# A two-layer graph network on one core: the prologue writes its rows and features once, and the shift moves into the first edge phase

## The chip, the cores and the metric

The kernel runs on 1 core of one Trainium2 chip. The metric is the device time of the program in microseconds (us), lower is better. The engines are TensorE (PE, its weight loads PEld), VectorE (DVE), ScalarE (ACT), GpSimd (POOL) and SyncE (SP); a letter q behind an engine's name is its instruction sequencer, which also issues DMAs.

## What is computed

The reference applies two graph layers with residuals to 6250 nodes of 96 features, over 106,250 edges sorted by destination. Cut to what matters here:

```python
h = maximum(layernorm(x), 0)
# layer 0, for every edge
edge_input = concatenate([h[src], edge_attr])
messages = gelu(edge_input @ mW1 + mb1) @ mW2 + mb2
gates = sigmoid(gelu(edge_input @ gW1 + gb1) @ gW2 + gb2)
aggregated = segment_sum(messages * gates, dst)
update = gelu(concatenate([h, aggregated]) @ uW1 + ub1) @ uW2 + ub2
x = x + layernorm(h + update) * ln_g + ln_b
h = maximum(layernorm(x), 0)
# layer 1: mean and maximum over neighbours, two batch norms, leaky relu
x = x + layer1(h, src, dst)
```

The term `ln_b` is the shift of this change: it is added to x once, at some time before layer 0's result is.

## The kernel before

Nodes are padded to 6656 and held as 52 tiles of 128, in 13 chunks of 4 tiles. Edges go in 208 groups of 4 tiles of 128. There are six stages, each a software pipeline written once per engine, with semaphores between the engines; a stage's body is called for each step s, and `step.item(lag)` is the chunk or group that is s minus lag. `walk` runs some steps unrolled, then a loop of the device (`Fori`), then the rest.

1. **Prologue** (functions `prepare`, `store0`). For each chunk DVE takes the moments of x (lines 911 and 915), POOL makes the inverse deviation `rstd` (463, 468), DVE the product `nmr` (919), ACT the normalized rows h into `h_tile` (579, four instructions), PE turns them (715), DVE copies the turned chunk into `h_chunk` (944), the rows into `h_nodes`, which lies in `self_feat` (945), and the chunk once more into `h_feat` (947); PE multiplies the chunk with the 96x192 weights (722), ACT evicts the product (587) into one of two slots of `table_rows`, which lie in `edge_work`, and SP stores it to `table0` in HBM (359). POOL adds the shift to the chunk of `x_nodes` (477), and at the end writes a row of ones into `h_feat` (482). DVE then makes the edge constants: `same` (953), which SP stores (365), the relative destinations, masks, and a cleared `sum_feat` (966).
2. **First edge phase** (`load0`, `gather0`, `edges0`). SP loads the indices (371) and the edge features (374) of a group, POOL gathers the 4 x 128 rows of `table0` by four indirect DMAs (495) into one of four slots of `rows`, PE adds them to the product of the edge features (754, 771), ACT takes two gelus (607, 610), DVE the logits (998), the weighted one-hot matrix (1017) and the sums (1026).
3. **Update**, the second table, 4. **second edge phase** (gathers at 543), 5. products and batch norm, 6. output.

Ahead of the first gather POOL waits for all table stores, for `same`, and for the group's indices. The gathers of a group then wait for its indices and for the slot's earlier rows:

```python
wait(pool, index_loaded[slot], (turn + 1) * 16)
wait(pool, rows_added, at - RING + 1)
```

On SP the program order is: x and weights, the four loads of edge data, the 13 table stores, the store of `same`, and only then the index loads of the first groups.

Of the kernel before, what the change touches and what calls it, by code (L numbers as in the profile page):

```python
# [29 lines left out]
P = 128  # L30
# [51 lines left out]

def wait(engine, sem, value):

    if not isinstance(value, int) or value > 0:
        engine.wait_ge(sem, value)


def hold(engine, passed):


    engine.sem_inc(passed, 1)


def gnn(nc, x, src_lanes, dst_lanes, dst_next_lanes, dst_ext, edge_attr_t,
        mW1, mb1, mW2, mb2, gW1, gb1, gW2, gb2, uW1, ub1, uW2, ub2, ln_g, ln_b,
        W_self1, W_neigh1, W_pool, b_pool, W_self2, W_neigh2, g1, beta1, g2, beta2, out):
    with ExitStack() as ctx:  # L98
# [28 lines left out]
        table_rows = edge_work[:, 0:2 * GROUP * ROW0].rearrange("p (s f) -> p s f", s=2)  # L127
# [100 lines left out]
        prep_kept = sem("prep_kept")  # L228
# [3 lines left out]
        prep_stored = sems("prep_stored", 2)  # L232
# [78 lines left out]
        staging = rows[:, :, :].rearrange("p a b -> p (a b)").bitcast(I32)  # L311
        row_dst = staging[:, 0:ET]
        row_prev = staging[:, ET:2 * ET]
        next_i = is_end[:, :].bitcast(I32)
        same = onehot[:, :, :, :].rearrange("p a b c -> p (a b c)")[:, 0:ET]
# [15 lines left out]
        def _(sp):  # L331
# [23 lines left out]
            def store0(step):  # L355
                if (c := step.item(3)):
                    at, slot, turn = c
                    wait(sp, prep_evac, at + 1)
                    sp.dma_start(tile_rows(table0)[:, bass.ds(at * 4, 4), :],
                                 table_rows[:, slot, :].rearrange("p (t f) -> p t f", f=ROW0))\  # L360
                      .then_inc(prep_stored[slot], 16)
            walk_nodes(sp, 3, store0)

            sp.wait_ge(same_made, 1)
            sp.dma_start(same_dst.rearrange("(p t) -> p t", p=P), same).then_inc(same_stored, 16)


# [8 lines left out]
            walk_edges(sp, 0, load0)  # L376
# [66 lines left out]
        def _(pool):  # L443
# [13 lines left out]
            def prepare(step):  # L457
# [12 lines left out]
                if (c := step.item(2)):  # L470
                    at, slot, turn = c
                    wait(pool, prep_h, at + 1)
                    if isinstance(at, int) and at == 0:
                        pool.wait_ge(table_weights_loaded, 16 * N_TABLE_WEIGHTS)
                    hold(pool, pool_passed)
# [9 lines left out]
            pool.wait_ge(prep_stored[0], 16 * ((NCH + 1) // 2))  # L485
            pool.wait_ge(prep_stored[1], 16 * (NCH // 2))
            pool.wait_ge(same_made, 1)
# [77 lines left out]
        def _(act):  # L565
            for to, of in ((w_table0[0:D, 0:D], mW1[0:D, :]), (w_table0[0:D, D:ROW0], gW1[0:D, :]),
                           (w_table0[D:D + 1, 0:D], as_row(mb1)), (w_table0[D:D + 1, D:ROW0], as_row(gb1)),
                           (shift_ln[:, :], ln_b.partition_broadcast(P))):
                act.dma_start(to, of).then_inc(table_weights_loaded, 16)


            def prepare(step):
                if (c := step.item(1)):
                    at, slot, turn = c
                    wait(act, prep_nmr, at + 1)
                    wait(act, prep_turned, at - 1)
                    wait(act, prep_kept, 2 * (at - 1))
                    for j in range(4):
                        last = nc.scalar.activation(h_tile[:, slot, j, :], x_nodes[:, bass.ds(at * 4 + j, 1), :]
                                                    .rearrange("p a f -> p (a f)"), ACT.Relu,  # L580
                                                    bias=nmr[:, slot, j:j + 1], scale=rstd[:, slot, j:j + 1])
                    last.then_inc(prep_h, 1)
                if (c := step.item(3)):
                    at, slot, turn = c
                    wait(act, prep_product, at + 1)
                    wait(act, prep_stored[slot], turn * 16)
                    nc.scalar.activation(table_rows[:, slot, :].rearrange("p (b f) -> p b f", b=2),
                                         ps[:, 2 + 2 * slot:4 + 2 * slot, 0:2 * ROW0], ACT.Copy).then_inc(prep_evac, 1)
# [634 lines left out]
```

## Time and profile before

| | |
|---|---|
| median of 3 runs | 2341.23 us (2336.71 to 2347.26) |
| the profiled execution: its time, its span | 2338.57 us, 2336.8 us |
| POOL busy | 1678.7 us (72%) |
| PE busy, DVE busy, ACT busy | 1651.3 us (71%), 1628.4 us (70%), 577.8 us (25%) |
| mean granted TensorE clock | 0.928 |
| prologue up to the first gather | 0 to 55.72 us |
| first edge phase, first to last gather | 55.7 to 1094.7 us |

Busy shares are means over stages with different limits; a stage is read by which wait ends last in it. The profiled execution lies inside the range of the three runs, 2.7 us under their median.

### The profile page before, as it was taken

The numbers are of one execution on the slowest core, as the hardware profiler recorded it, in microseconds if no ns is written. First come the engines' busy times: TensorE is split into PE (matmuls) and PEld (weight loads), VectorE is DVE, ScalarE is ACT, GpSimd is POOL, SyncE is SP. The second block draws the span as 40 slices with busy tenths as digits, with TensorE's granted clock in tenths as the row PEclk, the third lists the DMA queues.
The fourth block names the chain that finished last, engine by engine and source line by source line (L and its number), as shares of the span: only waits on it lengthen the run. The fifth ranks groups of instructions, "written<-read, shape, count | busy, mean of one in ns | idle before, by whom it ended". The sixth has DMA issues, their size and how long they took to land. (4 is left out here: it accounts for less than half of the span.)

```text
span 2336.8 us, 45163 instructions
## 1 busy us (share of the span) xinstructions
PE 1651.3 (71%) x8951; PEld 1227.9 (53%) x8951; DVE 1628.4 (70%) x6780; ACT 577.8 (25%) x1718; POOL 1678.7 (72%) x1794
## 2 busy tenths in 40 slices
PE   5777777777777777777877677666766667666665
PEld 4444444444444444444546566555655556556642
DVE  7666666666666666666667777777777777777767
ACT  5222222222222222222552122212212122222213
POOL 6777777777777777775557777777777777777733
PEclk9999999999999999999778888899899998998986
DMA  5333333333333333332134444444444444444421
GB/s 181 92 92 91 93 93 91 93 93 92 92 93 92 92 92 93 92 93 73 35 107 117 120 120 117 120 120 117 119 120 117 120 120 118 119 119 119 118 76 59
DMA packets 214453, 240.59 MB, mean 103 GB/s; under 512 B 97210, under 2 KB 165562, under 8 KB 214426
## 3 DMA queue, kind: packets, MB, share of 16 engines
q0 software_dynamic: 79872, 164.11, 26.8%
q1 hardware_dynamic: 134182, 76.07, 11.6%
q14 instruction: 19, 0.16, 0.0%
q8 instruction: 8, 0.13, 0.0%
q10 hardware_dynamic: 372, 0.12, 0.0%
HBM read 226.85 MB, written 13.26 MB: 103 GB/s over the span
## 5 line engine op out<-in xcount | busy, mean ns | idle before, releaser
L543 POOL DMA_INDIRECT rows<-table,indices x832 | 786.9, 946 | 266.4 <-issue 238.3
L495 POOL DMA_INDIRECT rows<-table,indices x832 | 786.8, 946 | 258.4 <-issue 257.8
L771 PE MATMUL ps<-rows,ident 128*128 128x384 f32 x832 | 325.5, 514 | 261.0 <-DMA rows<-table,indices 261.0
L670 ACT ACTIVATE ends<-ps,is_end 128x96 f32<-128x96 f32 x832 | 214.9, 341 | 822.1 <-PE ps L856 811.3
L1017 DVE TENSOR_SCALAR onehot<-ps,dst_rel,gate 128x128 f32<-128x128 f32 x832 | 336.5, 405 | 90.3 <-PE ps L764 86.1
L1117 DVE TENSOR_TENSOR_SCAN scanned<-stream,ps 96x512 f32<-96x512 f32 x208 | 252.3, 1213 | 154.5 <-PE ps L848 154.3
L1096 DVE TENSOR_SCALAR onehot<-ps,dst_rel 128x128 f32<-128x128 f32 x832 | 284.8, 343 | 88.7 <-PE ps L864 79.0
L848 PE MATMUL ps<-ident,rows 128*96 128x128 f32 x832 | 149.7, 309 | 272.1 <-DMA rows<-table,indices 271.2
L771 PEld LDWEIGHTS ps<-rows,ident 128*128 128x128 f32 x832 | 142.1, 190 | 361.2 <-DMA rows<-table,indices 304.8
L998 DVE CUSTOM_DVE_ANT_0 edge_work<-edge_work,ps 128x96 f32<-128x96 f32 x832 | 162.0, 250 | 225.2 <-ACT edge_work L607 225.2
L754 PE MATMUL ps<-w_edge,stream 128*128 128x384 f32 x832 | 303.9, 488 | 0.0
L840 PE MATMUL ps<-onehot,ends 128*96 128x128 f32 x1664 | 248.6, 297 | 46.8 <-ACT ends L670 43.1
L864 PE MATMUL ps<-onehot,rows 128*97 128x128 f32 x1664 | 263.5, 310 | 20.2 <-DVE onehot L1096 19.2
L607 ACT ACTIVATE edge_work<-ps 128x384 f32<-128x384 f32 x208 | 101.9, 490 | 672.6 <-PE ps L771 672.6
L848 PEld LDWEIGHTS ps<-ident,rows 128*96 128x96 f32 x832 | 92.0, 137 | 314.2 <-DMA rows<-table,indices 248.4
L840 PEld LDWEIGHTS ps<-onehot,ends 128*96 128x96 f32 x1664 | 212.7, 179 | 76.6 <-ACT ends L670 40.6
L864 PEld LDWEIGHTS ps<-onehot,rows 128*97 128x97 f32 x1664 | 228.8, 193 | 28.6 <-DVE sum_feat L1104 20.6
L764 PEld LDWEIGHTS ps<-onehot,edge_work 128*97 128x97 f32 x1664 | 205.7, 165 | 65.2 <-issue 36.0
L1026 DVE TENSOR_TENSOR sum_feat<-sum_feat,ps 97x128 f32 x832 | 230.2, 277 | 1.7 <-PE ps L764 0.7
L1110 DVE TENSOR_TENSOR max_feat<-max_feat,ps 96x128 f32 x832 | 229.8, 276 | 1.7 <-DVE max_feat L1110 1.1
L1104 DVE TENSOR_TENSOR sum_feat<-sum_feat,ps 97x128 f32 x832 | 227.9, 274 | 0.1
L764 PE MATMUL ps<-onehot,edge_work 128*97 128x128 f32 x1664 | 217.3, 274 | 3.9 <-DVE sum_feat L1026 2.8
(116 smaller groups left out, 1362.0 us busy)
## 6 DMA issues: line engine op xcount, KB each, us to landing
stream<-same_dst SPq DMA_DIRECT2D x208, 192.0 KB
rows<-table,indices POOLq DMA_INDIRECT x1664
stream<-in_edge_attr_t SPq DMA_DIRECT2D x208, 64.0 KB, 2.1
indices<-in_src_lanes SPq DMA_DIRECT2D x416, 2.0 KB, 1.6
table<-rows SPq DMA_DIRECT2D x13, 386.0 KB, 3.5
table<-edge_work SPq DMA_DIRECT2D x13, 384.0 KB, 2.5
stream<-inv_degree SPq DMA_DIRECT2D x13, 192.0 KB, 2.8
out<-x_nodes SPq DMA_DIRECT2D x13, 192.0 KB, 1.9
```

The costliest lines, as they stand in the source:

```text
L495: nc.gpsimd.indirect_dma_start(rows[:, slot, j * ROW0:(j + 1) * ROW0], None, table0[:, :], bass.IndirectOffsetOnAxis(ap=indices[:, slot, j ...
L543: nc.gpsimd.indirect_dma_start(rows[:, slot, j * ROW1:(j + 1) * ROW1], None, table1[:, :], bass.IndirectOffsetOnAxis(ap=indices[:, slot, j ...
L754: last = nc.tensor.matmul(ps[:, 2 * (slot % 2) + j, 0:2 * ROW0], stream[:, slot, 0:P], w_edge[:, 2 * j:2 * j + 2, :].rearrange("p t f -> p ...
L764: last = nc.tensor.matmul(ps[0:D + 1, 4 + slot % 2, j * P:(j + 1) * P], msg[:, slot % 2, j, :], onehot[:, slot % 2, j, :], start=True, sto ...
L771: last = nc.tensor.matmul(ps[:, 2 * (slot % 2) + j, 0:2 * ROW0], ident[:, :], rows[:, slot, 2 * j * ROW0:2 * (j + 1) * ROW0], start=False, ...
L840: last = nc.tensor.matmul(ps[0:D, 6 + slot % 2, j * P:(j + 1) * P], ends[:, slot % 2, j, :], onehot[:, slot, j, :], start=True, stop=True)
L848: last = nc.tensor.transpose(ps[0:D, slot % 2, j * P:(j + 1) * P], rows[:, slot, j * ROW1 + D + 1:(j + 1) * ROW1], ident[:, :])
L864: last = nc.tensor.matmul(ps[0:D + 1, 4 + slot % 2, j * P:(j + 1) * P], rows[:, slot, j * ROW1:j * ROW1 + D + 1], onehot[:, slot, j, :], s ...
L1017: last = nc.vector.tensor_scalar(onehot[:, slot % 2, j, :], columns_ps, dst_rel[:, bass.ds(at * GROUP + j, 1)], gate[:, slot % 2, j:j + 1] ...
L1026: nc.vector.tensor_tensor(window, window, ps[0:D + 1, 4 + slot % 2, j * P:(j + 1) * P], ALU.add)\
L1096: last = nc.vector.tensor_scalar(onehot[:, slot, j, :], columns_ps, dst_rel[:, bass.ds(at * GROUP + j, 1)], None, ALU.is_equal)
L1117: nc.vector.tensor_tensor_scan(scanned[:, slot % 2, :], stream[0:D, slot, :], ps[0:D, slot % 2, :], 0.0, ALU.mult, ALU.max).then_inc(scan_ ...
```

## The change

In the prologue, ACT writes h straight into `h_nodes`, PE turns it from there, and DVE copies the turned chunk straight into `h_feat`, from which PE multiplies; two of the three copies of a chunk are gone, as is POOL's shift. The evictions go to four slots in `rows` (the ring that the gathers fill later) in place of two in `edge_work`; the edge data that was staged in `rows` is staged in `onehot`. The ones in `h_feat` come by a DMA from ACT's queue in place of POOL's memset. SP issues the loads of the first four groups ahead of the table stores. POOL no longer waits for `same` before the first gather. PE's and DVE's prologue is unrolled (`walk_unrolled`). In the first edge phase DVE adds the shift to one tile of 128 nodes at every fourth group, with the shift held in PSUM. Two memsets of DVE move from the start to after `sum_feat` is cleared.

```diff
@@ storage
-        table_rows = edge_work[:, 0:2 * GROUP * ROW0].rearrange("p (s f) -> p s f", s=2)
+        table_rows = rows[:, :, 0:GROUP * ROW0]
...
-        prep_stored = sems("prep_stored", 2)
+        prep_stored = sems("prep_stored", RING)
...
-        staging = rows[:, :, :].rearrange("p a b -> p (a b)").bitcast(I32)
+        staging = onehot[:, :, :, :].rearrange("p a b c -> p (a b c)")
@@ SP
+            for at in range(RING):
+                load0(Step(0, at, RING, NG))
+
+            def store0(step):
...
-            walk_edges(sp, 0, load0)
+            walk(sp, NCH, 3, RING, 2 * RING, store0)
...
+            for at in range(RING, 2 * RING):
+                load0(Step(1, at - RING, RING, NG))
+            with sp.Fori(2, NG // RING) as turn:
+                for slot in range(RING):
+                    load0(Step(turn, slot, RING, NG))
@@ POOL
-                    chunk = x_nodes[:, bass.ds(at * 4, 4), :]
-                    nc.gpsimd.tensor_tensor(chunk, chunk, shift_ln[:, :].unsqueeze(1).to_broadcast([P, 4, D]), ALU.add)\
-                      .then_inc(prep_shifted, 1)
-            walk_nodes(pool, 2, prepare)
-
-            pool.wait_ge(prep_shifted, NCH)
-            nc.gpsimd.memset(h_feat[D:D + 1, :], 1.0).then_inc(biases_made, 1)
...
-            pool.wait_ge(same_made, 1)
+            walk_nodes(pool, 0, prepare)
+
+            for slot in range(RING):
+                pool.wait_ge(prep_stored[slot], 16 * -(-(NCH - slot) // RING))
@@ ACT
+            act.dma_start(h_feat[D:D + 1, :].rearrange("a (t p) -> a t p", p=P), ones[0:NT, :]).then_inc(biases_made, 16)
...
-                        last = nc.scalar.activation(h_tile[:, slot, j, :], x_nodes[:, bass.ds(at * 4 + j, 1), :]
+                        last = nc.scalar.activation(h_nodes[:, bass.ds(at * 4 + j, 1), :]
...
-            walk_nodes(act, 3, prepare)
+            walk(act, NCH, 3, RING, 2 * RING, prepare)
@@ DVE
-            nc.vector.memset(h_chunk[D:D + 1, :, :], 1.0).then_inc(cleared, 1)
-            nc.vector.memset(u_chunk[D:D + 1, :, :], 1.0).then_inc(cleared, 1)
...
-                    nc.vector.tensor_copy(h_chunk[0:D, slot, :], ps[0:D, slot, :]).then_inc(prep_copied, 1)
-                    nc.vector.tensor_copy(h_nodes[:, bass.ds(at * 4, 4), :], h_tile[:, slot, :, :]).then_inc(prep_kept, 1)
-                    wait(dve, prep_copied, at + 1)
-                    nc.vector.tensor_copy(h_feat[0:D, bass.ds(at * CHUNK, CHUNK)], h_chunk[0:D, slot, :])\
-                      .then_inc(prep_kept, 1)
-            walk_nodes(dve, 2, prepare)
+                    nc.vector.tensor_copy(h_feat[0:D, bass.ds(at * CHUNK, CHUNK)], ps[0:D, slot, :])\
+                      .then_inc(prep_copied, 1)
+            walk_unrolled(NCH, 2, 2, prepare)
...
             nc.vector.memset(sum_feat[:, :], 0.0).then_inc(sums_zero, 1)
+            nc.vector.memset(h_chunk[D:D + 1, :, :], 1.0).then_inc(cleared, 1)
+            nc.vector.memset(u_chunk[D:D + 1, :, :], 1.0).then_inc(cleared, 1)
...
+            nc.vector.tensor_copy(shift_ps, shift_ln[:, :]).then_inc(constants_placed, 1)
...
             def edges0(step):
+                if (c := step.item(0)) and c[1] == 0:
+                    tile = x_nodes[:, bass.ds(c[2], 1), :].rearrange("p a f -> p (a f)")
+                    nc.vector.tensor_tensor(tile, tile, shift_ps, ALU.add).then_inc(prep_shifted, 1)
```

How the order of the instructions moves, at two places. The first is DVE in the prologue, one chunk's turn from its moments to the next chunk's; before:

```order
L911 BN_STATS stats<-x_nodes 128x6 x4
L915 BN_AGGR mv<-stats 128x2 x4
L919 SCALAR_TENSOR_TENSOR nmr<-mv,rstd 128x4
L944 COPY h_chunk<-ps 96x512
L945 COPY self_feat<-h_tile 128x384
L947 COPY h_feat<-h_chunk 96x512
```

and in the changed kernel, where one copy is left between two chunks' moments:

```order
L906 BN_STATS stats<-x_nodes 128x6 x4
L910 BN_AGGR mv<-stats 128x2 x4
L914 SCALAR_TENSOR_TENSOR nmr<-mv,rstd 128x4
L938 COPY h_feat<-ps 96x512
L906 BN_STATS stats<-x_nodes 128x6 x4
```

The second is SP's queue from the last load of edge data on; before, the table stores stand first, and the first index load behind them and the store of `same`:

```order
L352 DMA is_end<-in_dst_next_lanes 128x832
L359 DMA table<-edge_work 128x4x192 x3
...
L359 DMA table<-edge_work 128x4x192 x4
L365 DMA same_dst<-onehot 128x832
L371 DMA indices<-in_src_lanes 128x4
L374 DMA stream<-in_edge_attr_t 128x128
```

and in the changed kernel, where four such pairs of loads (one is shown) stand ahead of the stores, and the fifth where the first was:

```order
L357 DMA is_end<-in_dst_next_lanes 128x832
L363 DMA indices<-in_src_lanes 128x4
L366 DMA stream<-in_edge_attr_t 128x128
...
L375 DMA table<-rows 128x4x192 x5
...
L375 DMA table<-rows 128x4x192 x4
L381 DMA same_dst<-onehot 128x832
L363 DMA indices<-in_src_lanes 128x4
```

## Rows read from the trace of the kernel before

**Rows 1.** The page's costliest groups: POOL's gathers of the first edge phase, PE's use of them.

```profile
L495 POOL DMA_INDIRECT rows<-table,indices x832 | 786.8, 946 | 258.4 <-issue 257.8
L771 PE MATMUL ps<-rows,ident 128*128 128x384 f32 x832 | 325.5, 514 | 261.0 <-DMA rows<-table,indices 261.0
```

**Rows 2.** Timeline, end of the prologue: start, us, engine, line, operation [idle before <-releaser].

```profile
44.72 5.74 POOL L482 MEMSET h_feat<- 1x6656 f32 x1
44.83 5.85 DVE L945 COPY self_feat<-h_tile 128x384 f32<-128x384 f32 x1
...
48.85 0.81 ACT L587 ACTIVATE edge_work<-ps 128x768 f32<-128x768 f32 x1 [2.51 <-DMA table<-edge_work]
...
50.93 1.01 DVE L953 TENSOR_TENSOR onehot<-rows 128x832 f32<-128x832 int32 x1
...
52.35 0.43 SPq L371 DMA_DIRECT2D indices<-in_src_lanes  x1
...
55.72 1.23 POOL L495 DMA_INDIRECT rows<-table,indices  x1 [5.25 <-issue]
55.83 0.43 SPq L374 DMA_DIRECT2D stream<-in_edge_attr_t  x1
```

**Rows 3.** Line 371, DMA to landing.

```profile
DMA to landing us min/median/max: 1.8/1.8/2.3
```

**Rows 4.** The arrival of x: SP's timeline, and the DMA issues from 0 to 75 us (KB, us to landing).

```profile
7.75 0.90 SPq L334 DMA_DIRECT2D x_nodes<-in_x  x2
...
x_nodes<-in_x SPq DMA_DIRECT2D x1, 768.0 KB, 6.2
```

**Rows 5.** DVE's timeline from 13.5 to 38.5 us: moments of chunks 4, 8, 9 and 12, and a step.

```profile
14.04 0.74 DVE L911 BATCH_NORM_STATS2 stats<-x_nodes 128x6 f32<-128x96 f32 x4
...
26.81 0.74 DVE L911 BATCH_NORM_STATS2 stats<-x_nodes 128x6 f32 x4
...
27.99 0.15 DVE L919 SCALAR_TENSOR_TENSOR nmr<-mv,rstd 128x4 f32<-128x4 f32 x1
...
28.87 0.34 DVE L945 COPY self_feat<-h_tile 128x384 f32 x1
...
29.47 0.73 DVE L911 BATCH_NORM_STATS2 stats<-x_nodes 128x6 f32 x4
...
37.89 0.72 DVE L911 BATCH_NORM_STATS2 stats<-x_nodes 128x6 f32<-128x96 f32 x4
```

**Rows 6.** Timeline of ACT and PE in the prologue.

```profile
17.36 0.64 PE L715 MATMUL ps<-ident,h_tile 128*96 128x128 f32 x4 [0.99 <-ACT h_tile L579]
...
17.84 1.47 PE L722 MATMUL ps<-w_table,h_chunk 97*128 97x192 f32 x8
...
18.18 0.67 DVE L944 COPY h_chunk<-ps 96x512 f32<-96x512 f32 x1
...
22.61 1.53 ACT L579 ACTIVATE h_tile<-x_nodes,nmr,rstd 128x96 f32 x4
...
24.04 0.79 ACT L587 ACTIVATE edge_work<-ps 128x768 f32<-128x768 f32 x1
...
24.73 1.53 ACT L579 ACTIVATE h_tile<-x_nodes,nmr,rstd 128x96 f32 x4
```

**Rows 7.** Line 359, the table stores: DMA to landing, and their first issue.

```profile
L359 SPq DMA_DIRECT2D table<-edge_work x13: 372/373/398, 15.1 to 49.7; - x13
...
DMA to landing us min/median/max: 2.5/2.5/6.7
```

**Rows 8.** DMA queues from 200 to 1000 us, SP's loads alone: packets, MB, share of 16 engines.

```profile
q1 hardware_dynamic: 46080, 10.83, 6.2%
```

**Rows 9.** Timeline: ACT's start into the first edge phase; DVE's memset at the program's start.

```profile
1.95 0.91 DVE L904 MEMSET h_chunk<- 1x1024 f32 x1 [0.27 <-issue]
...
69.20 1.28 ACT L607 ACT_TABLE_LOAD   x1 [19.55 <-PE ps L771]
```

**Rows 10.** Line 1026, DVE's sum of an SBUF and a PSUM operand, by itself.

```profile
L1026 DVE TENSOR_TENSOR sum_feat<-sum_feat,ps x832: 272/277/290, 79.2 to 1109.2; 97x128 f32 x167
```

More of the change, by code:

```diff
@@ L80, in walk_nodes, with walk_unrolled @@
     walk(engine, NCH, lags, 2, 6, body)
+def walk_unrolled(count, lags, unroll, body):
+    for s in range(count + lags):
+        body(Step(s // unroll, s % unroll, unroll, count))
 def wait(engine, sem, value):
@@ L309, in gnn @@
         block = ctx.enter_context(nc.Block())
-        staging = rows[:, :, :].rearrange("p a b -> p (a b)").bitcast(I32)
-        row_dst = staging[:, 0:ET]
-        row_prev = staging[:, ET:2 * ET]
+        staging = onehot[:, :, :, :].rearrange("p a b c -> p (a b c)")
+        same = staging[:, 0:ET]
+        row_prev = same.bitcast(I32)
+        row_dst = staging[:, ET:2 * ET].bitcast(I32)
         next_i = is_end[:, :].bitcast(I32)
-        same = onehot[:, :, :, :].rearrange("p a b c -> p (a b c)")[:, 0:ET]
         N_EDGE_LOADS = 4
@@ L352, in _ @@
             sp.dma_start(next_i, dst_next_lanes).then_inc(edges_loaded, 16)
[L355 to L365, printed above, removed]
             def load0(step):
@@ L375, in load0 @@
                   .then_inc(attr_loaded[slot], 16)
-            walk_edges(sp, 0, load0)
+            for at in range(RING):
+                load0(Step(0, at, RING, NG))
+            def store0(step):
+                if (c := step.item(3)):
+                    at, slot, turn = c
+                    wait(sp, prep_evac, at + 1)
+                    sp.dma_start(tile_rows(table0)[:, bass.ds(at * 4, 4), :],
+                                 table_rows[:, slot, :].rearrange("p (t f) -> p t f", f=ROW0))\
+                      .then_inc(prep_stored[slot], 16)
+            walk(sp, NCH, 3, RING, 2 * RING, store0)
+            sp.wait_ge(same_made, 1)
+            sp.dma_start(same_dst.rearrange("(p t) -> p t", p=P), same).then_inc(same_stored, 16)
+            for at in range(RING, 2 * RING):
[3 more added lines that the diff above has]
+                    load0(Step(turn, slot, RING, NG))
             for to, of in ((w_u1_h[0:D, :], uW1[0:D, :]), (w_u1_h[D:D + 1, :], as_row(ub1)),
@@ L575, in prepare @@
                     wait(act, prep_nmr, at + 1)
-                    wait(act, prep_turned, at - 1)
-                    wait(act, prep_kept, 2 * (at - 1))
                     for j in range(4):
-                        last = nc.scalar.activation(h_tile[:, slot, j, :], x_nodes[:, bass.ds(at * 4 + j, 1), :]
+                        last = nc.scalar.activation(h_nodes[:, bass.ds(at * 4 + j, 1), :]
+                                                    .rearrange("p a f -> p (a f)"), x_nodes[:, bass.ds(at * 4 + j, 1), :]
                                                     .rearrange("p a f -> p (a f)"), ACT.Relu,
-                                                    bias=nmr[:, slot, j:j + 1], scale=rstd[:, slot, j:j + 1])
+                                                    bias=nmr[:, slot % 2, j:j + 1], scale=rstd[:, slot % 2, j:j + 1])
                     last.then_inc(prep_h, 1)
@@ L584, in prepare @@
                     at, slot, turn = c
+                    bank = 2 + 2 * (slot % 2)
                     wait(act, prep_product, at + 1)
@@ L587, in prepare @@
                     nc.scalar.activation(table_rows[:, slot, :].rearrange("p (b f) -> p b f", b=2),
-                                         ps[:, 2 + 2 * slot:4 + 2 * slot, 0:2 * ROW0], ACT.Copy).then_inc(prep_evac, 1)
-            walk_nodes(act, 3, prepare)
-            act.wait_ge(prep_stored[0], 16 * ((NCH + 1) // 2))
-            act.wait_ge(prep_stored[1], 16 * (NCH // 2))
+                                         ps[:, bank:bank + 2, 0:2 * ROW0], ACT.Copy).then_inc(prep_evac, 1)
+            walk(act, NCH, 3, RING, 2 * RING, prepare)
             def edges0(step):
@@ L714, in prepare @@
                     for j in range(4):
-                        last = nc.tensor.transpose(ps[0:D, slot, j * P:(j + 1) * P], h_tile[:, slot, j, :], ident[:, :])
+                        last = nc.tensor.transpose(ps[0:D, slot, j * P:(j + 1) * P],
+                                                   h_nodes[:, bass.ds(at * 4 + j, 1), :].rearrange("p a f -> p (a f)"),
+                                                   ident[:, :])
                     last.then_inc(prep_turned, 1)
```

32 lines of the change are left out of this document (10 added, 22 removed).

## The prediction

> **What bounds the kernel.** I read the page's costliest groups first, then the timeline around the first gather, then DVE, ACT and PE chunk by chunk in the prologue. In the first edge phase POOL issues 832 gathers: 786.8 us busy and 258.4 us idle before them, of which 257.8 us is "issue", so no other engine is waited for [rows 1]. Taking off the 5.25 us ahead of the first gather [rows 2], (786.8 + 258.4 - 5.25) / 832 = 1.25 us each, 1040 us in all. PE, on the other side, waits 261.0 us for the rows of these gathers [rows 1]. So this phase is as long as the issuing of its gathers, whatever DVE, ACT and PE do within it, and it ends when its first gather starts plus a constant. The change acts almost wholly ahead of that point. What counts is by how much the first gather, at 55.72 us [rows 2], moves.
>
> What holds it there is a chain of the prologue's end. POOL's memset of the ones (5.74 us) and DVE's copy of the last rows start together and both take nearly 6 us [rows 2]; `same` follows at 50.93; behind it in SP's queue goes the index load, issued at 52.35 and landing up to 2.3 us later [rows 2, 3], at 54.65; the first gather follows 1.1 us after that.
>
> **The change, part by part.**
>
> *What does not move.* The prologue's early part is tied to the arrival of x: the piece with chunks 4 to 7 is the first of the two issued from 7.75 on, it lands 6.2 us later, and chunk 4's moments start at 14.04, as soon as it is there [rows 4, 5]. The weights ahead of it in the queue are the same, so this start stays. The two memsets that leave DVE's start (0.91 us each [rows 9]) therefore give nothing.
>
> *The copies.* A step of DVE takes 29.47 - 26.81 = 2.66 us, of which the two copies that go take 29.47 - 28.87 = 0.60 us [rows 5]; 2.06 us is left. ACT becomes the slowest: four instructions of line 579 and one of line 587 take 24.73 - 22.61 = 2.12 us from turn to turn [rows 6]. PE needs 0.64 + 1.47 = 2.11 us [rows 6], about the same. Before, the eight steps from chunk 4's moments to chunk 12's took 37.89 - 14.04 = 23.85 us, 2.98 each, as they held a stall besides DVE's 2.66 [rows 5]. I take 2.2 us for a step of the changed kernel: ACT's 2.12 and 0.08 for its waits. The bounds are DVE's 2.06 and the old 2.66.
>
> *POOL's shift* goes out of the prologue. Nothing waited for it there but POOL's own `rstd`, so I count it at nothing beyond the step above. The new DMA of ones is issued behind ACT's weights, long before PE's first matmul, and is covered by the wait for x.
>
> *Four slots and the loads ahead of the stores.* The first store was issued at 15.1 and took up to 6.7 us to land, behind the edge data, against 2.5 us for the middle one [rows 7]; with two slots ACT's third eviction waited for it. With four it is the fifth that waits. The eight loads now ahead of the stores take DMA time: SP's loads hold 6.2% of the 16 engines [rows 8], and a group (5.0 us) issues one pair, so a pair costs 0.31 us and four cost 1.25 us. The first store then lands at 15.1 + 6.7 + 1.25 = 23.1. The fifth eviction is ready about then: h of chunk 4 starts at 14.04 + 2.06 + 1.18 (moments to `nmr`, 27.99 - 26.81) + 0.18 = 17.5, and the eviction comes two turns and one h later, 17.5 + 4.4 + 1.43 = 23.3 [rows 5, 6]. So I count the queue at nothing. That 0.31 us is the lower bound of a pair; the upper is what SP takes to issue the pairs, four in 55.83 + 0.43 - 52.35 = 3.9 us [rows 2], which I use for a rival. I take the lower because it is measured over the whole phase, where the loads share the engines with the gathers.
>
> *The prologue's new end.* ACT's h of chunk 12 starts at 17.5 + 8 x 2.2 = 35.1. Then come h 1.53, turning 0.64, copy 0.67, product 1.47 and eviction 0.79 [rows 6], 5.1 us, with 0.3 us for five hand-overs: the last store is issued at 40.5, lands 2.5 us later [rows 7], and the first gather follows 1.1 us after, at 44.1. The indices are there long before. I add 0.9 us for what the stretch before shows once in 38 us, an eviction that waited 2.51 us for a store [rows 2], at somewhat under even odds: **first gather at 45.0, 10.7 us earlier** (without the 0.9, 11.6).
>
> *The start of the edge phase behind it.* The gathers may run four groups (16 x 1.25 = 20 us) ahead of PE's first sum, and need it then, at 65.0. That sum came at 69.20 - 50.93 = 18.3 us after `same` began [rows 2, 9]; now `same` begins when the last copy ends, 45.0 - 1.1 - 2.5 - 0.79 - 1.47 - 0.1 = 39.0, and the two memsets moved there add 2 x 0.91 and some 0.2: 59.3. That leaves 5.7 us of cover, so the later setup and the memsets cost nothing.
>
> *The shift in the edge phase.* 52 additions on DVE with one operand in PSUM, the nearest row being 277 ns [rows 10], 14.4 us of DVE's time in 1040. Their cover is that DVE's results are waited for by PE, and PE waits for gathers. Bounds: nothing, and 14.4 us if each held the gathers up for its full length; I take nothing, since POOL's idle time is all issue [rows 1].
>
> *Sum:* against the profiled execution, 2338.57 - 10.7 = 2327.9 us. The median of the runs shown is 2341.23, 2.7 us above that execution, so on the median I forecast 2341.2 - 10.7 = **2330.5 us**, 0.46% less. About 0.5%, 11.7 us, is what a measurement of this kernel tells from no change, and this sits just inside it.
>
> **The rivals.**
>
> 1. *A cleaner prologue.* Nothing goes wrong in the new stretch, and ACT keeps up with DVE's 2.06 us: 8 x 2.06 in place of 8 x 2.2 is 1.1 us earlier, and without the 0.9 the first gather starts at 43.0, 12.7 us earlier: 2328.5. For it: four slots take away the stall of the old stretch. Against: ACT's 2.12 and PE's 2.11 leave no slack. 38%, cases over 11.7 us all taken together.
> 2. *The loads hold back the stores.* If a pair costs what its issue does, four cost 3.9 us, the first store lands at 25.7, and the fifth eviction waits 2.4 us; all later ones shift: 8.3 us earlier, 2332.9. For it: the first store's 6.7 us show that it waits for everything issued ahead [rows 7]. Against: 6.2% [rows 8]. 8%. The Trainium skill (DMA: Bandwidth & Descriptors, section on queues, rings and completion order) says that descriptors of one ring are consumed in the order of the ring, and the 6.7 us agree. The same page's bandwidth section has 0.68 us for 4 KB and 0.95 us for 64 KB; by these the four pairs would cost some 6.5 us (an estimate from that page), and the time would be 2335.5.
> 3. *The edge pipeline starts too late.* If the setup behind the last copy takes over 5.7 us longer than before, the seventeenth gather waits and the gain shrinks by the excess; with the whole gain lost the time is 2341. For it: three memsets stand in that chain now. Against: the cover. 4%.
> 4. *Slower: the shift lands on the gathers' path.* DVE issues the addition ahead of a group's logits; if each held PE's sum, and so the freeing of a gather slot, the 52 would cost 14.4 us and the time would be 2341.2 - 10.7 + 14.4 = 2344.9. From 0.21 us each it eats the gain, from 0.43 us each the kernel is slower by over 0.5%. For it: DVE and POOL visibly stretched each other at 44.8 [rows 2]. Against: line 1026, of the same kind of operands, runs 832 times beside gathers that wait for nothing [rows 1, 10]. 4%, of which 3% over the bound.
>
> The forecast's own case, a gain of 8.5 to 11.7 us, has the remaining 46%.
>
> **How the numbers follow.** Faster by over 0.5% is rival 1: 0.38. Slower by over 0.5%: 0.03. The rest, 46 + 8 + 4 + 1, is 0.59. The range goes from 2324.5 us (rival 1, and 4 us for the spread of the runs, which were 10.6 us apart) to 2337 (rival 2 with 4 us, which holds most of rivals 2 and 3); rival 4 is outside.
>
> **What would show it.** Right: the first gather between 43 and 47 us, its release a table store and not an index load; the moments of chunk 4 still at 14; steps of 2.1 to 2.3 us behind it with ACT the engine without idle time; 1.25 us from gather to gather with idle "issue" only, so that the last gather moves by what the first did; the shift's 52 instructions at about 0.28 us. Wrong: a gap of POOL's behind the sixteenth gather (rival 3), gathers further apart than 1.25 us (rival 4), an eviction that waits for a store in the fifth chunk (rival 2), or an end that moves by clearly less than the first gather.

## The result, and the profile after

The changed kernel takes 2324.94 us (median of 5 runs, 2323.76 to 2326.6), the kernel before 2336.71 us (5 runs, the three shown ahead and two more, 2335.11 to 2347.26). The ratio is 0.9945, with a 95% interval of 0.9932 to 0.9959: 11.8 us on the medians, 0.55%, with 9.6 to 15.9 us inside the interval. Measured twice more beside the kernel before, the ratio was 0.9946 (0.9929 to 0.9963) and 0.9935 (0.9914 to 0.9955). So on the medians the kernel is faster by a little more than 0.5%, three times out of three, where I held a gain just under it, 10.7 us, for the likeliest; each of the three intervals still reaches to both sides of 0.5%. The profiled execution took 2324.94 us, its span 2323.1 us; before 2338.57 and 2336.8.

From the page of the changed kernel, the groups that answer to [rows 1]:

```profile
L492 POOL DMA_INDIRECT rows<-table,indices x832 | 786.4, 945 | 263.0 <-issue 250.9
L769 PE MATMUL ps<-rows,ident 128*128 128x384 f32 x832 | 326.2, 515 | 259.7 <-DMA rows<-table,indices 259.6
```

The first edge phase is bound as before: the gathers are as long to 0.4 us, 250.9 of the 263.0 us of idle time before them are issue and 10.0 the wait ahead of the first one, and PE waits for their rows nearly as long (259.7 us, 261.0 before). The prologue is what changed. From its timeline (start, us, engine, line, operation, [idle before <-releaser]), the arrival of chunk 4, one step in the middle, and the end:

```profile
13.88 0.74 DVE L906 BATCH_NORM_STATS2 stats<-x_nodes 128x6 f32<-128x96 f32 x4 [1.02 <-DMA x_nodes<-in_x]
...
15.19 2.58 PE L720 MATMUL ps<-w_table,h_feat 97*128 97x192 f32 x8
...
22.78 1.53 ACT L576 ACTIVATE self_feat<-x_nodes,nmr,rstd 128x96 f32<-128x96 f32 x4
...
24.21 0.80 ACT L586 ACTIVATE rows<-ps 128x768 f32<-128x768 f32 x1
...
24.68 0.13 DVE L914 SCALAR_TENSOR_TENSOR nmr<-mv,rstd 128x4 f32<-128x4 f32 x1
...
24.84 1.47 PE L720 MATMUL ps<-w_table,h_feat 97*128 97x192 f32 x8
24.91 1.53 ACT L576 ACTIVATE self_feat<-x_nodes,nmr,rstd 128x96 f32<-128x96 f32 x4
...
38.46 1.01 DVE L944 TENSOR_TENSOR onehot<-onehot 128x832 f32<-128x832 int32 x1
...
40.45 0.81 ACT L586 ACTIVATE rows<-ps 128x768 f32<-128x768 f32 x1 [0.49 <-PE ps L720]
...
44.46 5.61 DVE L957 MEMSET sum_feat<- 97x6656 f32 x1 [1.34 <-PE ps L737]
44.89 1.23 POOL L492 DMA_INDIRECT rows<-table,indices  x1 [10.02 <-DMA table<-rows]
```

Chunk 4's moments start at 13.88 (14.04 before [rows 5]), when x lands. A step is 24.91 - 22.78 = 2.13 us, and ACT has no idle time in it. The first gather is released by a table store and starts at 44.89; in [rows 2] it started at 55.72. By line, the stores, the evictions, the moved addition and the gathers of both edge phases (ns min/median/max, first and last start; and what released them):

```profile
L375 SPq DMA_DIRECT2D table<-rows x13: 359/360/803, 16.4 to 41.3; - x13
...
DMA to landing us min/median/max: 2.6/2.7/6.4
...
L586 ACT ACTIVATE rows<-ps x13: 791/810/812, 14.6 to 40.5; 128x768 f32<-128x768 f32 x13
...
  PE ps L720: 3.6, 4
...
L988 DVE TENSOR_TENSOR x_nodes<-x_nodes,ps x52: 245/254/255, 54.3 to 1067.3; 128x96 f32 x50, 128x96 f32<-128x96 f32 x2
...
L492 POOL DMA_INDIRECT rows<-table,indices x832: 942/946/1227, 44.9 to 1083.4; - x167
...
L540 POOL DMA_INDIRECT rows<-table,indices x832: 942/946/1109, 1190.6 to 2229.0; - x167
```

No eviction waits for a store any more; the stores land in 2.7 us, the first in 6.4, much as before [rows 7].

Where the 13.6 us between the two profiled spans came from, cut at the gathers' first and last starts (in the kernel before 55.7, 1094.7, 1204.8 and 2244.0):

| stretch | before | after | gain |
|---|---|---|---|
| prologue, to the first gather | 55.7 | 44.9 | 10.8 |
| first edge phase | 1039.0 | 1038.5 | 0.5 |
| between the edge phases | 110.1 | 107.2 | 2.9 |
| second edge phase | 1039.2 | 1038.4 | 0.8 |
| last gather to the end | 92.8 | 94.1 | -1.4 |

The first row is the forecast, 10.7. The third is a stretch whose code the change does not touch. The windows of that stretch from 40 to 50 us after its start (length, busy time and instructions of PE, PEld, DVE, ACT, POOL, then the granted clock as a share of 2.4 GHz, DMA share and GB/s), before:

```profile
1134.70:1144.70 10.00, 10.00 (x28) 5.96 (x27) 7.18 (x41) 6.75 (x18) 6.44 (x10) 0.50 0.10 32
```

and after:

```profile
1123.40:1133.40 10.00, 9.30 (x48) 6.27 (x47) 8.22 (x45) 7.73 (x21) 7.37 (x11) 0.83 0.13 42
```

Before, the granted clock is 0.50: PE is at its lower level of 1.2 GHz in all of it and busy all the time with 28 instructions. After, it is 0.83, which is full clock in two thirds of it, and 48 get done. Why it stands at another level there was the question for the experiments.

### The profile page after: what moved, and what is told of

The parts are those of the page before. It is cut to its first block and busy times, and to the rows that moved or that the text cites. A ratio compares the mean times of both kernels' runs of the same rounds, so it can differ in the third digit from the quotient of the medians.

```text
span 2323.1 us, 45036 instructions
## 1 busy us (share of the span) xinstructions
PE 1646.0 (71%) x8951; PEld 1223.9 (53%) x8951; DVE 1625.9 (70%) x6807; ACT 576.9 (25%) x1718; POOL 1658.2 (71%) x1780
## 5 line engine op out<-in xcount | busy, mean ns | idle before, releaser
L492 POOL DMA_INDIRECT rows<-table,indices x832 | 786.4, 945 | 263.0 <-issue 250.9
L769 PE MATMUL ps<-rows,ident 128*128 128x384 f32 x832 | 326.2, 515 | 259.7 <-DMA rows<-table,indices 259.6
L837 PE MATMUL ps<-onehot,ends 128*96 128x128 f32 x1664 | 245.1, 294 | 44.1 <-ACT ends L666 42.0
```

The lines of the kernel that those rows point to most:

```text
L492: nc.gpsimd.indirect_dma_start(rows[:, slot, j * ROW0:(j + 1) * ROW0], None, table0[:, :], bass.IndirectOffsetOnAxis(ap=indices[:, slot, j ...
L769: last = nc.tensor.matmul(ps[:, 2 * (slot % 2) + j, 0:2 * ROW0], ident[:, :], rows[:, slot, 2 * j * ROW0:2 * (j + 1) * ROW0], start=False, ...
L837: last = nc.tensor.matmul(ps[0:D, 6 + slot % 2, j * P:(j + 1) * P], ends[:, slot % 2, j, :], onehot[:, slot, j, :], start=True, stop=True)
```

## The experiments

All times are beside the kernel before on the same chip: 2336.95 us for e1 to e4, 2343.61 for e5 to e8, 2336.54 for e9 to e12, 2337.19 for e13 to e16, 2337.95 for e17 to e19. "The stretch" is the time from the last gather of the first edge phase to the first of the second.

### The parts, one at a time

**Two copies back on DVE**, to places that nobody reads:

```diff
                     nc.vector.tensor_copy(h_feat[0:D, bass.ds(at * CHUNK, CHUNK)], ps[0:D, slot, :])\
                       .then_inc(prep_copied, 1)
+                    nc.vector.tensor_copy(h_tile[:, slot, :, :], h_nodes[:, bass.ds(at * 4, 4), :])
+                    wait(dve, prep_copied, at + 1)
+                    nc.vector.tensor_copy(h_chunk[0:D, slot, :], h_feat[0:D, bass.ds(at * CHUNK, CHUNK)])
```

> The two copies that the change removed are put back on DVE, behind the one that stays; their results are used by nothing. If the copies set the step, it goes from 2.13 back to about 2.7 us (2.06 + 0.60 of DVE) and the first gather comes 8 x 0.55 = 4.4 us later, at 49.3, the time 4.4 us up. If ACT or the stores set it, the first gather stays within 1 us of 44.9.

The step was 2.42 us, the first gather at 46.7, the time 2326.92 (0.9955, 0.9941 to 0.9970). So the copies alone cost 0.3 us of a step and some 2 us in all, half of what I expected; the old 2.66 us of a step held more than them.

**The first loads behind the stores** again:

```diff
-            for at in range(RING):
-                load0(Step(0, at, RING, NG))
...
-            for at in range(RING, 2 * RING):
-                load0(Step(1, at - RING, RING, NG))
+            for at in range(2 * RING):
+                load0(Step(at // RING, at % RING, RING, NG))
```

> The first four groups' loads go behind the stores and the store of the mask again, the rest of the change stays. If this order carried much, as it did in the chain before (index load issued at 52.35, gather at 55.7), several us come back. By the changed kernel's own rows little does: the mask is ready at 39.5, the last store is issued at 41.3, so the index load would be issued at 42.2 and land at 44.3, and the first gather comes at about 45.4, 0.5 us later.

First gather at 45.2, time 2325.77 (0.9952, 0.9936 to 0.9969): near the 45.4 expected, and 0.3 to 1.2 us behind the first gathers of the changed kernel's three profiles (44.9, 44.6 and 44.0). In the changed kernel the eight loads landed one behind the other between the last load of edge data, at 20.88, and 22.40: 1.5 us for all eight. That is near the 1.25 us of the forecast. The first store landed at 22.8 us there and at 21.9 with the loads behind it, so it lost 0.9 us to them. The second rival's 3.9 us did not come about. Nor did the some 6.5 us that I had estimated from the Trainium skill (DMA: Bandwidth & Descriptors, bandwidth section), whose figures are for transfers issued by GpSimd: for these eight, issued by SP and queued behind larger ones, the measurement decides.

**No shift at all:**

```diff
-                if (c := step.item(0)) and c[1] == 0:
-                    tile = x_nodes[:, bass.ds(c[2], 1), :].rearrange("p a f -> p (a f)")
-                    nc.vector.tensor_tensor(tile, tile, shift_ps, ALU.add).then_inc(prep_shifted, 1)
```

> The 52 additions of the shift in the first edge phase are left out (the output lacks ln_b). If they cost nothing, as forecast, first to last gather stays at 1038.5 us within 0.5 and the time within noise of the changed kernel; if each held the gathers by its 0.28 us, the phase would be 14 us shorter without them.

This kernel leaves the term `ln_b` out of its output. The first edge phase took 1039.1 us, against 1038.5 with the shift's 52 additions (13.2 us of DVE's time): they cost nothing. The time was 2327.84 (0.9956, 0.9940 to 0.9973), though its first gather, at 43.8, came earlier than the changed kernel's. Its stretch took 112.5 us. That is taken up below.

**Two slots** for the table rows in place of four (the waits and the stores' semaphores go with them):

```diff
-                    nc.scalar.activation(table_rows[:, slot, :].rearrange("p (b f) -> p b f", b=2),
+                    nc.scalar.activation(table_rows[:, slot % 2, :].rearrange("p (b f) -> p b f", b=2),
```

> The evictions of the changed kernel use two slots again, the rest of the change stays. The first store lands at 22.8 us, and with two slots the third eviction waits for it, which came at 19.6 to 19.9 with four: if the slots matter, everything behind shifts by about 2.9 us and the first gather comes at 47.5; if the stall is made up by faster steps behind it, at 45. The first phase itself stays at 1039 us.

First gather at 50.8, 3 us later than expected; 0.9977 (0.9967 to 0.9987). The timeline of ACT and PE shows both the wait and what it drew with it:

```profile
22.87 0.81 ACT L586 ACTIVATE rows<-ps 128x768 f32<-128x768 f32 x1 [3.95 <-DMA table<-rows]
...
25.16 1.09 PE L711 MATMUL ps<-ident,self_feat 128*96 128x128 f32 x4 [4.25 <-ACT self_feat L576]
26.04 2.45 PE L720 MATMUL ps<-w_table,h_feat 97*128 97x192 f32 x7
```

The third eviction waits 3.95 us for the first store, behind it h, and behind h PE idles 4.25 us; then PE comes back at half clock (a turn takes 1.09 us in place of 0.64, and the granted clock is 0.64 from 24 to 26 us and 0.50 from 26 to 28). The four slots are thus worth some 6 us here, more than any other part. The kernel before had a piece of the same kind, which the 2.98 us of its mean step held: PE idle for 2.37 us ahead of its turn at 24.20, which then took 1.09 us, with a granted clock of 0.50 from 24 to 26 us.

**SP's order alone**, on the kernel before: loads of four groups ahead of the stores, and POOL no longer waiting for `same`:

```diff
+            for at in range(RING):
+                load0(Step(0, at, RING, NG))
...
-            pool.wait_ge(same_made, 1)
```

> The kernel before, with SP's part of the change alone: edge data staged in the one-hot tile, the first four groups' loads ahead of the stores, no wait of POOL for the mask. Its last store landed at 52.2 us, so the first gather should come 1.0 to 1.1 us behind it, at 53.2, 2.5 us earlier than before; if the order of the loads were what carried the change, it would come 8 to 11 us earlier.

First gather at 53.4, as expected: 2.3 us earlier. Time 0.9985 (0.9973 to 0.9997).

**The shift on POOL in the prologue** again:

```diff
+                    nc.gpsimd.tensor_tensor(chunk, chunk, shift_ln[:, :].unsqueeze(1).to_broadcast([P, 4, D]), ALU.add)\
+                      .then_inc(prep_shifted, 1)
-            walk_nodes(pool, 0, prepare)
+            walk_nodes(pool, 2, prepare)
```

> The shift goes back to POOL in the prologue (1.0 us a chunk), out of the first edge phase; the rest of the change stays. If POOL's turn then sets the step (0.23 + 1.04 + 1.0 us and its waits, about 2.55 against 2.13), the first gather comes 8 x 0.4 = 3.3 us later, at 47.9. If the removed shift was worth nothing, as the forecast had it, the first gather stays within 0.7 us of 44.6.

The step was 2.35 us, the first gather at 45.9, 1 to 2 us later than in the changed kernel's profiles; 2326.14 (0.9962, 0.9948 to 0.9976). So the shift did have a price, though less than the one end of this expectation and more than the other. Its timeline shows where:

```profile
26.23 1.00 POOL L488 TENSOR_TENSOR x_nodes<-x_nodes,shift_ln 128x384 f32 x1
...
26.62 0.62 DVE L923 SCALAR_TENSOR_TENSOR nmr<-mv,rstd 128x4 f32<-128x4 f32 x1
```

DVE's `nmr` starts during POOL's addition and ends with it, at 27.24: 0.62 us for what takes 0.13 in the changed kernel (24.68 above); eight of them between 20 and 40 us took 652 ns on average, and 133 in the changed kernel. ACT's h waits for `nmr`. The Trainium skill (SBUF — State Buffer, section on SBUF's two separate sides) says that DVE and GpSimd share a pair of ports under an exclusive lock, which a DVE operation with two SBUF inputs needs against a GpSimd operation that reads SBUF, and that the loser blocks until the other's instruction ends. These two rows agree: `nmr` has two SBUF inputs, and it ends when the addition does.

**The ones alone**, on the kernel before: the DMA in place of POOL's memset:

```diff
-            nc.gpsimd.memset(h_feat[D:D + 1, :], 1.0).then_inc(biases_made, 1)
...
+            act.dma_start(h_feat[D:D + 1, :].rearrange("a (t p) -> a t p", p=P), ones[0:NT, :]).then_inc(biases_made, 16)
```

> The kernel before with one part alone: the ones come by the DMA, so POOL's memset of 5.74 us at the prologue's end is gone. DVE's last copy should take its usual 0.35 us in place of 5.85, the mask is ready near 46, and the next wait is the last store, issued at 49.7; the index load behind it lands near 52.5 and the first gather comes at about 53.5, 2 us earlier. If the memset were the whole of the prologue's end, it would come 5.5 us earlier, at 50.2.

First gather at 54.7, 1.1 us earlier; 0.9986 (0.9977 to 0.9995). I expected twice that.

**The shift alone**, on the kernel before (off POOL, onto DVE in the first edge phase):

> The kernel before with one part of the change alone: POOL's addition of the shift leaves the prologue, and DVE adds it in the first edge phase. First gather 55.7 as before, or up to 1 us earlier if POOL's shift also stretched the copies. Theory C: the stretch between the phases is 106 to 109, and the kernel 1 to 4 us faster than before. Theory A: the stretch differs from 110.1 by chance of the moment, and as likely gets longer, 110 to 113; time within 2 us of before.

First gather at 52.6, 3.0 us earlier, where I had allowed 1; 0.9989 (0.9979 to 0.9998); its stretch took 111.1. The unrolling of PE's and DVE's prologue and the place of the staged edge data were not tried by themselves. Taken singly, then, SP's order is worth 2.3 us, the ones 1.1 and the shift 3.0 on the kernel before; the copies 2 and the slots 6 on the changed one. They add up to 14, and the change as a whole moved the first gather by 10.8 to 11.8 (from 55.7 to between 44.9 and 44.0): the parts share waits.

### The stretch between the edge phases

**The changed kernel again,** with nothing altered:

> The changed kernel once more. Theory A (the change acts through the first gather alone; what the end gained beyond it came from where the granted TensorE clock stood at half in the stage between the two edge phases): first gather again at 44.9 us, but the stretch from the last gather of the first phase to the first of the second, 110.1 us before and 107.2 after, comes out different again in this execution, by 1 us or more. Theory B (the change itself shortens that stretch): 107.2 us again, within 0.3.

2324.72 us, 0.9946 (0.9929 to 0.9963), first gather at 44.6, stretch 106.2: 1.0 us from the first profile, at the edge of what theory A asked. Over these profiles another pattern stood out: all kernels with the addition in the first edge phase had stretches of 106.2 to 109.0 us, all others 110.1 to 112.6. That became theory C. **A pause ahead of the first gather** moves the moment alone (two powers, or five):

```diff
+            for again in range(2):
+                wait(pool, paused, again)
+                nc.gpsimd.tensor_tensor(rstd2[:, 0, :], var_eps[:, :], power[:, :], ALU.pow).then_inc(paused, 1)
+            pool.wait_ge(paused, 2)
```

> The changed kernel with a pause of two of POOL's powers (1.04 us each, some 2.2 us in all) between the last table store and the first gather; nothing else. First gather at about 47.0. Theory A (where the granted clock falls to half in the stretch between the two edge phases depends on the moment at which the stretch begins, so any edit moves it): that stretch, 107.2 us in the changed kernel, differs by over 1.5 us. Theory C (it is the addition's place in the first edge phase that shortens the stretch: all eight kernels profiled so far that have it there took 106.2 to 109.0, all five that have not took 110.1 to 112.6): the stretch stays at 106 to 109, and the time is 2324.9 + 2.2 = 2327.1.

> The same with five powers, some 5.6 us: first gather at about 50.4. Theory A: a stretch that is anywhere from 106 to 113. Theory C: 106 to 109, and the time is 2330.5. If the end moves by clearly more or less than the pause, the constant of my prediction is no constant even for a change that touches nothing but the moment of the first gather.

First gathers at 46.6 and 49.2 (47.0 and 50.4 expected), stretches of 110.1 and 107.9, times 2327.43 (0.9951, 0.9934 to 0.9968) and 2331.19 (0.9974, 0.9961 to 0.9987). The first is outside theory C's range, as is the 111.1 of the shift alone, above. **The kernel without the shift once more** decided it:

> The kernel without the shift once more (ln_b is added nowhere; this part of the computation is left out), for how far the stretch repeats from one execution of the same kernel to the next: it was 112.5 us in the first. If what the clock does there is chance from one execution to the next, it can be anything between 106 and 113; if it belongs to the kernel (both theories), 111.5 to 113.5.

Its gathers by line, in the first execution and in the second:

```profile
L492 POOL DMA_INDIRECT rows<-table,indices x832: 942/946/1226, 43.8 to 1082.9; - x167
...
L540 POOL DMA_INDIRECT rows<-table,indices x832: 942/946/1109, 1195.4 to 2234.4; - x167
```

```profile
L492 POOL DMA_INDIRECT rows<-table,indices x832: 942/946/1227, 43.9 to 1082.7; - x167
...
L540 POOL DMA_INDIRECT rows<-table,indices x832: 942/946/1110, 1188.8 to 2227.7; - x167
```

The same program, its stretch begun at the same moment to 0.2 us, took 112.5 us once and 106.1 once. The windows of its first 40 us, and then of the 19 us behind them, in the first execution:

```profile
1082.90:1122.90 40.00, 27.33 (x86) 13.57 (x84) 24.56 (x106) 9.21 (x24) 10.32 (x14) 0.79 0.03 6
1122.90:1141.90 19.00, 17.95 (x65) 13.14 (x66) 10.97 (x55) 13.31 (x35) 11.26 (x16) 0.55 0.14 43
```

and in the second:

```profile
1082.70:1122.70 40.00, 31.41 (x85) 16.81 (x84) 24.24 (x107) 9.89 (x26) 10.50 (x14) 0.65 0.03 6
1122.70:1141.70 19.00, 17.42 (x96) 11.77 (x95) 16.01 (x81) 15.44 (x40) 14.16 (x20) 0.94 0.20 64
```

PE is busy for 17.95 and 17.42 of the 19 us; mostly at the lower level (0.55) it got 65 instructions done, mostly at full clock (0.94) 96, and DVE and ACT follow it. The lower level was not absent from the faster execution: it lay in the first 40 us (0.65 against 0.79), where the same work got done, 85 instructions and 86. Theories A and C both fall as sole causes: neither the moment nor the shift's place sets the stretch by itself. What is left, theory D, is a swing from one execution to the next. **Both kernels once more:**

> The kernel before, unchanged, once more. The kernel without the shift had a stretch between the two edge phases of 112.5 us in one execution and of 106.1 in another, so theory C has fallen, and what is left (theory D) is that the stretch swings from one execution of one kernel to the next. Theory D: the stretch of the kernel before, 110.1 us in the first profile, is anywhere between 106 and 113; its first gather stays within 0.5 us of 55.7. If before keeps to 110 to 112 and the changed kernel to 106 to 108, some part of the change has shortened it after all.

> The changed kernel, a third profile. Theory D: first gather at 44 to 45.3, the stretch between the phases anywhere between 106 and 113 (107.2 and 106.2 in the first two). If it is 106 to 107.5 a third time, the kernel has a tendency of its own there.

From the first gather to the end of the span, and the stretch within it (us):

| kernel | first gather | stretch | first gather to end |
|---|---|---|---|
| before, two profiles | 55.7, 55.5 | 110.1, 110.3 | 2281.0, 2281.1 |
| changed, three profiles | 44.9, 44.6, 44.0 | 107.2, 106.2, 109.7 | 2278.2, 2278.1, 2280.6 |
| no shift, two | 43.8, 43.9 | 112.5, 106.1 | 2283.4, 2278.1 |
| shift alone, on before | 52.6 | 111.1 | 2284.3 |

The changed kernel's third stretch took 109.7 us, 3.5 more than its second, so the swing is in this kernel too. The kernel before stayed where it was. (Times: e15 2325.01, e17 2337.83 with 0.9998, 0.9987 to 1.0009, e19 2324.05.)

Over all 20 profiles, those of the next section too, the stretch goes with the granted clock from its 40th to its 60th us:

| granted clock, 40 to 60 us | profiles | stretch, us |
|---|---|---|
| 0.57 to 0.70 | 7 | 110.1 to 112.6 |
| 0.74 | 3 | 109.0 to 110.1 |
| 0.83 to 0.95 | 10 | 106.1 to 108.3 |

The first row holds all five profiles of the kernel before and of single parts put into it, the first execution without the shift, and the kernel with the shift back on POOL; the other two hold everything else. So the swing does not look like chance alone: the old prologue leans to the long stretch and the changed one to the short. Why is not shown.

### The arrival of x

If chunk 4 waits for x, bringing x earlier should move the first gather. In these four kernels the loads of edge data go behind the first table stores, and x moves. **All of x ahead of SP's weights,** and then **with 24 warm-up matmuls on PE besides**:

```diff
+            load_x(2)
+            load_x(3)
             for to, of in ((w_edge...
-            load_x(2)
-            load_x(3)
```

> The changed kernel with all four pieces of x issued ahead of the edge weights, and the four loads of edge data behind the second to fifth table store. If the arrival of x at 13.8 us is what holds the chunks from the fifth on, they start about 4 us earlier, PE at half its granted clock gives some of it back, and the first gather comes at about 42.8, 2 us earlier; if ACT's 2.13 us step alone set the stretch from the start, it stays at 44.6.

> The kernel with x first, and 24 matmuls of the identity on PE ahead of the prologue, into a bank that is written later, so that the granted clock may be at its full level when the first chunk comes. If PE's half clock holds the first chunks (turning 1.06 and product 2.6 us in place of 0.64 and 1.47), the first gather comes at about 41.7, 3 us earlier than in the changed kernel; if not, at the same 42.8 as with x first alone.

Both missed: first gathers at 46.4 and 47.0, 0.9958 (0.9944 to 0.9972) and 0.9952 (0.9935 to 0.9969). PE's first turn in the first of them:

```profile
12.06 1.27 PE L712 MATMUL ps<-ident,self_feat 128*96 128x128 f32 x5 [12.06 <-DMA h_feat<-ones]
```

It waited for the DMA of ones, which ACT issues at 2.9 us in both kernels and which came late once all of x stood on SP's queue; in the changed kernel the first turn was at 9.26, released by ACT's h. The Trainium skill (DMA: Bandwidth & Descriptors, section on issuing engines that are not separate queues) says that transfers of all issuing engines run on the same 16 DMA engines and interleave; the wait agrees. In the second, the warm-up ended at 9.4 us, PE then idled for 2.74 us, and from 13 to 18 us the granted clock was 0.50 again. **x behind the first eight weights,** with 40 matmuls:

```diff
+            for k in range(40):
+                nc.tensor.matmul(ps[:, 6 + k % 2, 0:P], ident[:, :], ident[:, :], start=True, stop=True)
```

> The changed kernel with the last two pieces of x issued right behind the edge weights' eight loads (not ahead of them, which delayed the table weights to 11.3 us), the edge data behind the second to fifth store, and 40 matmuls of the identity ahead of PE's prologue. Chunk 4's moments should start near 12 in place of 13.9, and PE turn the first chunks at its full granted clock: first gather at about 42.0, 2.6 us earlier than the changed kernel, and the time lower by 2 to 3 us if the stretch between the phases is of the same length. If the early part is held by something else, the first gather stays at 44 to 45.

A miss again: 46.5, 0.9960 (0.9946 to 0.9974). The matmuls held PE until 13.3 us, longer than anything else did. **With 16 of them:**

> The kernel with the rest of x moved ahead of five of SP's weights and with warm-up matmuls on PE, 16 of them in place of 40. In the run with 40 they held PE until 13.3 us, 4 us longer than its first turn had to wait. With 16 (40 took 10.6 us, of which those up to 6.8 us ran at half the clock: 4.1 us for 9 or 10, then 0.21 us each) they end at about 8.2, PE's first turn comes at 8.6, chunk 4's moments at about 13, and with the clock full from some 7 us on the first gather comes at 42 to 43.5, 1.5 to 3 us earlier than in the changed kernel; time 2322 to 2324, if the stretch between the phases is 107. Rival: the clock falls again when PE waits for x between 9 and 14, and nothing is won: 44.5 or later.

```profile
9.07 0.61 PE L714 MATMUL ps<-ident,self_feat 128*96 128x128 f32 x4 [0.60 <-ACT self_feat L577]
```

The first turn takes 0.61 us, where the changed kernel's took 1.06; chunk 4's moments start at 12.15, and the first gather at 42.3, as expected, 1.6 to 2.5 us ahead of the changed kernel's. How much of that is x and how much the warm-up was not tried apart. The time is 2323.64 us, 0.9937 (0.9916 to 0.9959), beside 0.9935 for the changed kernel on the same chip: no gain can be told there, and 2 us are less than the swing of the stretch.

## Why the prediction was right, and where it failed

- **Right: the bound and the chain.** The edge phase is as long as before, the first gather moved, its release is a table store.
- **Right: chunk 4's start** (14.04 forecast, 13.88) **and the step** (2.2, measured 2.13, ACT without idle time). Rival 1's 2.06 was too low.
- **Right by luck: the first gather** at 45.0 (44.9). The 0.9 us that I allowed for an eviction waiting for a store was not needed: no eviction waited. What took its place was a slow start of PE: a product took 2.58 us at 15.19 in place of the 1.47 that it takes from 18.04 on, and h of chunk 4 started at 18.5 in place of 17.5. The two-slot kernel's product took 2.77 us at a granted clock of 0.50, so the lower level is the likely reason; but the granted clock reads 1.00 here, so it is not shown. In five profiles with this same prologue (three of the changed kernel, two without the shift) the product that starts at about 15 us took 2.58, 2.47, 1.86, 1.47 and 1.47 us, and the first gather started at 44.9, 44.6, 43.9, 44.0 and 43.8. Their mean, 44.2, is the 44.1 of my sum without the 0.9.
- **Right: the queue, the cover of the edge phase's start, the shift there,** all counted at nothing. Rivals 2, 3 and 4 did not come about. Rival 1, to which I gave every gain over the bound, did not come about as I described it either: its first gather at 43.0 was reached in none of the five.
- **Failed: "What counts is by how much the first gather, at 55.72 us [rows 2], moves."** The first edge phase does end when its first gather starts plus a constant (1039.0 us, then 1038.5). But my sum carried that to the end of the program and put everything behind the phase at nothing, without a row for it. From the first gather to the end it took 2278.1 to 2283.4 us in kernels whose code there is the same but for the 52 additions, 5.3 us apart in two executions of one program. In the profiled pair 2.8 us came from there on top of the 10.8. On the medians the gain was 11.8, 12.2 and 13.9 us, each over the bound of 11.7. The part that a trace shows to swing is the stretch between the phases, and it goes with the granted clock there; what sets that clock stays open.
- **Mis-sized: the 0.9 us.** With 11.6 us in place of 10.7, and 11.4 on the mean of the five profiles, the first gather alone comes to within 0.3 us of the bound. Which side of it the median falls on is then decided by tenths, and the two chances should have been close to even.
- **The base of the sum.** I took 10.7 us off a median of three runs, 2341.23; over five runs it is 2336.71, and 2336.5 to 2338.0 in four of the five later groups of runs. Of the 5.6 us by which 2330.5 is too high, 4.5 are this.
- **Mis-sized: what carries the step.** POOL's shift, of which I wrote "I count it at nothing beyond the step above", costs 1 to 2 us if it is put back and gives 3.0 alone; the four slots are worth 6; the two copies, on which I rested the step's gain, 2.

## What to carry to other kernels

Before a gain of half a per cent is forecast from one trace, profile the same program a second time and cut both at the same instructions: a stretch that the change doesn't touch can move by half of the gain. Price a chain of small parts by the slowest engine of the new step, not part by part, as parts taken singly share waits and do not add up. A transfer moved forward in one engine's queue can delay what other engines issued. Warm-up matmuls did best here when they ended just ahead of the first real work: 40 of them held it up, 24 ended 2.7 us too soon for another order of loads, and with 16 the first product took its fast 1.47 us.

## What the runs showed of the hardware that I had not expected

- One program's stretch of some 107 us took 106.1 and 112.5 us in two executions that started it at the same moment to 0.2 us; PE's granted clock was 0.94 and 0.55 in the same 19 us of it. Over 20 profiles, stretches of 110.1 us and more had a granted clock of 0.57 to 0.74 in their 40th to 60th us, those of 108.3 and less one of 0.83 to 0.95.
- A DVE instruction on 128x4 elements took 0.62 us in place of 0.13 because POOL's addition ran beside it, and ended with it.
- PE idle for 4.25 us came back at half clock (0.50 from 26 to 28 us): what began as an eviction's wait of 3.95 us cost 6 us at the first gather.
- Eight small loads queued behind larger ones landed within 1.5 us, 0.19 us each.
